# Moving the q, k and v projections and the next batch's transposes within the head steps of a fused attention and expert kernel

**Trace summary.** The page is one execution under the profiler, slowest core; times in us unless marked ns, Lnnn a source line. Parts: engine busy times, 40 slices in busy tenths (PEclk is TensorE's granted clock), DMA queues, the critical chain, the costliest instruction groups (busy, mean ns, idle before and its releaser), DMA issues. The chain is left out here.

```text
span 1575.5 us, 34977 instructions
## 1 busy us (share of the span) xinstructions
PE 1360.9 (86%) x10319; PEld 1084.7 (69%) x10319; DVE 770.0 (49%) x2394; ACT 671.8 (43%) x1636; POOL 702.1 (45%) x1171
## 2 busy tenths in 40 slices
PE   3688898899899788888988988869899899999997
PEld 2466666666666566666666666559788799888886
DVE  2456677677678677667766766621111111111111
ACT  3255555555555455545545555513222222222222
POOL 4234545545545544544544453334443444443433
PEclk9999899899889989989988998969999999999999
DMA  5334544544534544543454444649999999999993
GB/s 123 97 92 121 135 110 123 136 110 127 142 105 128 140 107 117 124 131 102 124 132 114 117 115 110 216 146 322 306 286 303 304 301 346 298 328 308 300 314 86
DMA packets 220189, 281.47 MB, mean 179 GB/s; under 512 B 15472, under 2 KB 189168, under 8 KB 220144
## 3 DMA queue, kind: packets, MB, share of 16 engines
q1 hardware_dynamic: 207856, 262.03, 55.7%
q0 software_dynamic: 12288, 18.88, 5.6%
HBM read 227.90 MB, written 52.43 MB: 178 GB/s over the span
## 5 line engine op out<-in xcount | busy, mean ns | idle before, releaser
L873 DVE TENSOR_REDUCE mx<-sm_ps 128x2 f32<-128x512 f32 x512 | 341.8, 684 | 218.5 <-PE sm_ps L464 217.6
L759 ACT ACTIVATE prob<-st_ps 128x512 f32<-128x512 f32 x512 | 293.0, 593 | 180.9 <-PE st_ps L474 178.8
L464 PE MATMUL sm_ps<-k_stack,q_stack 96*128 96x256 bf16 x1024 | 216.6, 297 | 128.3 <-DMA k_stack<-k_dram 126.9
L1232 POOL DMA_INDIRECT out<-prob,idx_out x64 | 102.9, 1608 | 257.5 <-DMA out<-prob,idx_out 168.6
L464 PEld LDWEIGHTS sm_ps<-k_stack,q_stack 96*128 96x128 bf16 x1024 | 87.5, 104 | 184.1 <-issue 126.0
L474 PE MATMUL st_ps<-q_stack,k_stack 98*128 98x256 bf16 x1024 | 211.1, 290 | 0.7 <-ACT prob L759 0.5
L487 PE MATMUL av_ps<-prob,v_ones 128*32 128x256 f32 x2048 | 161.5, 440 | 0.0
L831 ACT ACTIVATE prob<-sm_ps,b1c 128x128 f32<-128x128 f32 x256 | 73.2, 369 | 185.3 <-PE sm_ps L679 185.3
L831 ACT ACTIVATE prob<-st_ps,b1c 128x128 f32<-128x128 f32 x256 | 73.2, 369 | 179.0 <-PE st_ps L679 179.0
L679 PEld LDWEIGHTS sm_ps<-prob,w1r 128*128 128x128 f32 x1024 | 122.1, 196 | 2.5 <-DVE prob L1046 0.9
L679 PE MATMUL sm_ps<-prob,w1r 128*128 128x128 f32 x1024 | 122.4, 279 | 0.5 <-DVE prob L1046 0.5
(11 more groups left out here) (155 smaller groups left out, 2347.1 us busy)
## 6 DMA issues: line engine op xcount, KB each, us to landing
w1r<-in_L_ffn_w SPq DMA_DIRECT2D x64, 1024.0 KB, 7.6
w2r<-in_L_ffn_w SPq DMA_DIRECT2D x64, 1024.0 KB, 5.7
q_dram<-q_parts SPq DMA_DIRECT2D x32, 384.0 KB, 2.7
k_dram<-k_parts SPq DMA_DIRECT2D x32, 384.0 KB, 2.7
q_stack<-q_dram SPq DMA_DIRECT2D x64, 192.0 KB
k_stack<-k_dram SPq DMA_DIRECT2D x64, 192.0 KB
rows_dram<-rows SPq DMA_DIRECT2D x32, 320.0 KB, 2.3
xb<-in_x SPq DMA_DIRECT2D x32, 256.0 KB, 9.3
```

The costliest lines, as they stand in the source:

```text
L464: last = mm(sm_ps[h % 2][:, t], q_stack[p][0:ROWS, h, t * P:(t + 1) * P], k_stack[p][0:ROWS, h, :], start=True, stop=True)
L759: nc.scalar.activation(prob[quad % 2][:, s % 4], st_ps[s % 2][:], ACT.Exp, scale=float(HD) ** -0.5).then_inc(prob_s, 1)
L873: v.tensor_reduce(mx[b1_.parity][:, :, s], sm_ps[s % 2][:], AX.X, ALU.max).then_inc(mx_s, 1)
L1232: g.indirect_dma_start(out_rows[:, :], bass.IndirectOffsetOnAxis(ap=idx_out[p][:], axis=0), y[p], None, compute_op=ALU.add).then_inc(y_out ...
```

**Timings so far.**

- median of 3 runs: 1587.22 us (1585.11 to 1590.05)
- span of the profiled execution: 1575.5 us
- PE busy, whole span: 1360.9 us (86%)
- DVE, ACT, POOL busy: 770.0, 671.8, 702.1 us
- start of the first head of three batches in a row: 611.2, 641.92, 672.09 us
- PE idle just before the latter two: 4.66, 3.85 us, released by the load of k_stack
- 611.20 to 641.90 us: PE, DVE, ACT, POOL busy: 26.07, 21.36, 16.08, 14.90 us
- granted clock, 617 to 624 us: 1.00
- granted clock, 641.90 to 646.50 us: 0.52

**Task.**

```python
x = x + xattn(layernorm(x), ctx)          # x (32, 256, 256), ctx (32, 256, 192)
x = x + ffn(layernorm(x))                 # 64 experts, top 3, capacity 128

def xattn(x, cond):
    q = (x @ q_w + q_b).reshape(B, N, 16, 16).transpose(0, 2, 1, 3)
    kv = (cond @ kv_w + kv_b).reshape(B, condN, 2, 16, 16)
    k = kv[:, :, 0].transpose(0, 2, 1, 3)
    v = kv[:, :, 1].transpose(0, 2, 1, 3)
    attn = softmax(einsum('bhnd,bhmd->bhnm', q * 16 ** -0.5, k))
    out = einsum('bhnm,bhmd->bhnd', attn, v)
    return out.transpose(0, 2, 1, 3).reshape(B, N, 256) @ proj_w + proj_b
```

**Change tried.** k's three parts are written in reversed order in DRAM, so that both stacks are made of plain loads; before, q's stack used loads that repeat a part. The pairs of parts that are multiplied stay the same six. On every engine the q projection goes from step 4 to step 0, k's from 6 to 3, v's from 11 to 6, the transposes of the second half of the row maxima from 1 to 2, the next batch's ctx transposes from 14 to 11, and its x transposes to step 13, one iteration before they stood at step 0. The waits on wa_ps follow the new order of its users. GpSimd's pieces move with them, and SyncE's list is reordered.

```diff
-Q_RUNS = ((0, 0, 1, 3), (3, 1, 1, 2), (5, 2, 1, 1))
+Q_RUNS = ((0, 0, 3), (3, 0, 2), (5, 0, 1))
-K_RUNS = ((0, 0, 3, 1), (3, 0, 2, 1), (5, 0, 1, 1))
+K_RUNS = ((0, 0, 3), (3, 1, 2), (5, 2, 1))
+Q_ORDER, K_ORDER = (0, 1, 2), (2, 1, 0)
...
-                    src = dram[p][part * HD:(part + parts) * HD, cols]
-                    if times > 1:
-                        src = src.unsqueeze(0).to_broadcast([times, parts * HD, HALF * S])
...
+                if b0.valid:
+                    store_parts(b0, q_dram, q_parts, q1_s, qp_s, q_out)
+                if b2_.valid:
                     load_neg(b2_, 1)
                 if b0.valid:
-                    store_parts(b0, q_dram, q_parts, q1_s, qp_s, q_out)
+                    store_parts(b0, k_dram, k_parts, k1_s, kp_s, k_out)
...
                 if b0.valid:
-                    store_parts(b0, k_dram, k_parts, k1_s, kp_s, k_out)
                     load_q(b0, 0)
+                    load_k(b0, 0)
                 if b1_.valid:
                     load_neg(b1_, 0)
-                if b0.valid:
-                    load_k(b0, 0)
...
# TensorE
-                    if s == 0 and b0.valid:
-                        wait(pe, xn_s, b0.n * NT + NT)
-                        wait(pe, cT_s, b0.n * 4 + 4)
+                    if s == 13 and nxt.valid:
+                        wait(pe, xn_s, nxt.n * NT + NT)
+                        wait(pe, cT_s, nxt.n * 4 + 4)
...
-                    if s == 4 and b0.valid:
+                    if s == 0 and b0.valid:
                         wait(pe, xT_s, b0.n * 2 + 2)
                         wait(pe, xp_s, b0.n + 1)
-                        if b2_.valid:
-                            wait(pe, neg2_s, b2_.n * 2 + 2)
                         project(wq, x_parts, P, q_p)
...
-                    if s == 6 and b0.valid:
+                    if s == 3 and b0.valid:
                         wait(pe, cT_s, b0.n * 4 + 4)
                         wait(pe, cp_s, b0.n * 2 + 2)
-                        wait(pe, qr_s, b0.n * 2 + 2)
+                        if b2_.valid:
+                            wait(pe, neg2_s, b2_.n * 2 + 2)
+                        else:
+                            wait(pe, qr_s, b0.n * 2 + 2)
                         project(wk, c_parts[b0.parity], DC2, k_p)
-                    if s == 11 and b1_.valid:
-                        wait(pe, neg2_s, b1_.n * 2 + 1)
+                    if s == 6 and b1_.valid:
+                        if b0.valid:
+                            wait(pe, kr_s, b0.n * 2 + 2)
...
-                    if s == 14 and nxt.valid:
+                    if s == 11 and nxt.valid:
                         wait(pe, c_in[nxt.parity], (nxt.half + 1) * DMA)
                         if b1_.valid:
-                            wait(pe, v_s, b1_.n + 1)
+                            wait(pe, neg2_s, b1_.n * 2 + 1)
...
-                    if s == 1 and b2_.valid:
+                    if s == 2 and b2_.valid:
                         if b0.valid:
-                            wait(pe, xT_s, b0.n * 2 + 2)
+                            wait(pe, qr_s, b0.n * 2 + 2)
...
                         max_rows(b2_, 1)
...
                     if s == 8 and b1_.valid:
-                        if b0.valid:
-                            wait(pe, kr_s, b0.n * 2 + 2)
...
+                        wait(pe, v_s, b1_.n + 1)
                         max_rows(b1_, 0)
# VectorE
-                    if s == 2 and b2_.valid:
+                    if s == 3 and b2_.valid:
                         neg_second(b2_, 1)
...
-                    if s == 4 and b0.valid:
-                        rest(q1_s, qb, q_parts, qr_s, kp_s, b0.n * 2)
+                    if s == 1 and b0.valid:
+                        rest(q1_s, qb, q_parts, Q_ORDER, qr_s, kp_s, b0.n * 2)
...
-                    if s == 7 and b0.valid:
-                        rest(k1_s, kb, k_parts, kr_s, qp_s, b0.n * 2 + 2)
+                    if s == 4 and b0.valid:
+                        rest(k1_s, kb, k_parts, K_ORDER, kr_s, qp_s, b0.n * 2 + 2)
```

More of the change, by code:

```diff
@@ L332, in load_stack @@
                 settle(sp)
-                for blk, part, parts, times in runs:
-                    src = dram[p][part * HD:(part + parts) * HD, cols]
-                    if times > 1:
-                        src = src.unsqueeze(0).to_broadcast([times, parts * HD, HALF * S])
-                    sp.dma_start(stack[p][blk * HD:(blk + parts * times) * HD, heads, :].rearrange("r h t -> r (h t)"),
-                                 src).then_inc(stack_in[p][hf], DMA)
+                for blk, part, parts in runs:
+                    sp.dma_start(stack[p][blk * HD:(blk + parts) * HD, heads, :].rearrange("r h t -> r (h t)"),
+                                 dram[p][part * HD:(part + parts) * HD, cols]).then_inc(stack_in[p][hf], DMA)
             def load_q(b, hf):
@@ L541, in iteration @@
                         last.then_inc(attT_p, 1)
-                    if s == 6 and b0.valid:
+                    if s == 3 and b0.valid:
                         wait(pe, cT_s, b0.n * 4 + 4)
                         wait(pe, cp_s, b0.n * 2 + 2)
-                        wait(pe, qr_s, b0.n * 2 + 2)
+                        if b2_.valid:
+                            wait(pe, neg2_s, b2_.n * 2 + 2)
+                        else:
+                            wait(pe, qr_s, b0.n * 2 + 2)
                         project(wk, c_parts[b0.parity], DC2, k_p)
-                    if s == 11 and b1_.valid:
-                        wait(pe, neg2_s, b1_.n * 2 + 1)
+                    if s == 6 and b1_.valid:
+                        if b0.valid:
+                            wait(pe, kr_s, b0.n * 2 + 2)
+                        elif b2_.valid:
+                            wait(pe, neg2_s, b2_.n * 2 + 2)
                         for t in range(NT):
@@ L584, in iteration @@
                         last.then_inc(bt_p, 1)
-                    if s == 1 and b2_.valid:
+                    if s == 2 and b2_.valid:
                         if b0.valid:
-                            wait(pe, xT_s, b0.n * 2 + 2)
+                            wait(pe, qr_s, b0.n * 2 + 2)
                         else:
-                            wait(pe, v_s, b2_.n + 1)
+                            wait(pe, neg2_s, b2_.n * 2 + 1)
                         max_rows(b2_, 1)
@@ L597, in iteration @@
                     if s == 8 and b1_.valid:
-                        if b0.valid:
-                            wait(pe, kr_s, b0.n * 2 + 2)
-                        else:
-                            wait(pe, neg2_s, b2_.n * 2 + 2)
+                        wait(pe, v_s, b1_.n + 1)
                         max_rows(b1_, 0)
@@ L743, in neg_first, with first_part @@
                     nc.scalar.activation(neg1[:], wa_ps[0:HALF, 0], ACT.Copy, scale=-1.0).then_inc(neg1_s, 1)
-                def first_part(made, bias, parts, stored, done):
+                def first_part(made, bias, parts, order, stored, done):
                     wait(act, made, b0.n + 1)
@@ L749, in first_part @@
                     for half in range(2):
-                        nc.scalar.activation(parts[:, 0, half, :], wa_ps[:, half], ACT.Identity,
+                        nc.scalar.activation(parts[:, order[0], half, :], wa_ps[:, half], ACT.Identity,
                                              bias=bias[:, half:half + 1]).then_inc(done, 1)
@@ L777, in iteration @@
                                                  bias=neg_top[:, t:t + 1]).then_inc(expl_s, 1)
-                    if s == 4 and b0.valid:
-                        first_part(q_p, qb, q_parts, q_out, q1_s)
+                    if s == 0 and b0.valid:
+                        first_part(q_p, qb, q_parts, Q_ORDER, q_out, q1_s)
                     if s == 6 and b3.valid:
@@ L783, in iteration @@
                         copy(turned[:].rearrange("p t c q -> p t (c q)"), wd_ps[:], attT_s)
-                    if s == 6 and b0.valid:
-                        first_part(k_p, kb, k_parts, k_out, k1_s)
+                    if s == 3 and b0.valid:
+                        first_part(k_p, kb, k_parts, K_ORDER, k_out, k1_s)
                     if s == 8 and b1_.valid:
@@ L809, in iteration @@
                             copy(cT[0:k, c, :], wa_ps[0:k, c], cT_s)
+                    if s == 13 and nxt.valid:
+                        wait(act, xT_p, nxt.n + 1)
+                        wait(act, q_p, nxt.n)
+                        copy(x_parts[:, 0], wa_ps[:], xT_s)
+                        wait(act, xp_s, nxt.n)
+                        copy(xT[:], wa_ps[:], xT_s)
             act.wait_ge(pool_c, 2)
@@ L858, in neg_second, with rest @@
                                            ALU.subtract).then_inc(neg2_s, 1)
-                def rest(first, bias, parts, done, before, count):
+                def rest(first, bias, parts, order, done, before, count):
                     wait(dve, first, b0.n * 2 + 2)
@@ L865, in rest @@
```

(38 more changed lines are left out.)

**Outcome.** New time over old: 1.0374, so slower.

The changed kernel takes 1647.32 us (median of 4 runs, 1638.01 to 1650.31), the one before 1586.16 us (4 runs, 1574.36 to 1590.05): a ratio of 1.0374, with a 95% interval from 1.0322 to 1.0426. It is slower by 3.7%, where 1535 us was forecast. The profiled execution of the kernel before was a short one for it, so the two profiles lie 72 us apart and the medians 61.

The account below looks back on a forecast made before the run. TensorE was taken to bound the attention stage: 24.1 + 1.1 + 1.2 + 1.7 = 28.1 us a batch, 28.8 with leftovers, against 30.5; 1.7 us less for some 30 batches, about 52 us, gives 1535 us, range 1485 to 1578.

Parts of the forecast that it names:

- TensorE bounds the stage: Attention stage: TensorE sets the time; without the k_stack wait and low clock a batch takes about 24.1 us instead of 30.5.
- three new waits of 1.1, 1.2 and 1.7 us: TensorE waits on wa_ps before the q projection (1.1 us), the maxima's transposes (1.2 us) and the k projection (1.7 us).
- the last term of the sum: Per batch, up to 1 us left of the load wait and of the clock loss, taking 28.1 us to 28.8.
- plain q loads move the same bytes, so I count nothing for them: Loads of q's stack: the plain form moves the same bytes as before, so no gain or cost was counted.
- mostly from the batch being longer inside: Time won for k's load comes mostly from a longer batch, since k's store falls hardly earlier than before.
- k's load would gain 1.6 us from its place ahead of the row-maximum loads: SyncE's list: k's load followed k's store by 4.5 us, of which the reordering gives back 1.6.
- k's store would fall near 17 us into the batch: With the three new waits, k's store comes near 17 us into the batch, hardly earlier than before.
- The rival that the forecast named: New waits add 4 us while k's load keeps a 3 us wait and low clock: 1600 us; chance of slower 0.12.

**Why the prediction was wrong.**

The main cause first. The change joins two things of opposite sign. The plain loads, put alone into the kernel before, brought it to 1390.1 us, 196 us less than its 1586.16. The moves of the projections and transposes, which with the order of the stores in SyncE's list are all that stands between that kernel and the changed one at 1647.32 us, cost 257 us. They make TensorE wait three times a batch for wa_ps, the PSUM bank that the projections and transposes share, and for what feeds it (125.2 us over the profile), and let its clock fall to 1.2 GHz behind these waits; between the two profiles TensorE's idle time grows by 125.4 us and the time of its unchanged 10319 matmuls by 134.5 us. With the waits filled with matmuls whose results are overwritten, the clock stayed at 1.00 from 300 to 700 us, and the changed kernel took 1566.01 us, 81 us less. By its profile about 120 of the 134.5 us are the clock.

- That TensorE bounds the stage, and that a batch takes 24.1 us without the wait for k's load and without the low clock: right. The plain loads put alone into the kernel before gave a batch of 24.1 us with TensorE busy in 400.00 of 400 us.
- That three new waits of 1.1, 1.2 and 1.7 us would come, from the shared bank: right in place and in sum. They measured 1.56, 1.26 and 1.31 us on average, 4.1 us together against 4.0 forecast.
- The step that failed, for the side of the outcome: the last term of the sum, 24.1 + 4.0 us and "up to 1 us left" of the load wait and the clock loss, for which 0.7 was put in. It took the low clock for a companion of the one long wait, to leave with it. The load wait did go, but in a batch of the changed kernel TensorE is busy for 28.27 us, 4.2 more than 24.1, and the batch took 33.0 us, not 28.8. The three short waits cost more clock than the long one: matmuls took 77.0 us longer in the kernel before than with the plain loads alone (1360.9 against 1283.9 us), and 134.5 us longer in the changed one. The long wait held part of the low stretch itself (0.58 from 639.00 to 641.90 us, nothing running); the short ones end before the clock falls, and all of the low stretch is then paid in work. By the section "A second HAM failure mode: psum-queue depth-cycling" of the Trainium skill's page "TensorE: Matmul & The Clock Gate", short idles between groups of matmuls, from cycling through PSUM, can make the clock swing between its two levels; this trace agrees, with waits of 1.30 to 1.47 us in one batch and stretches at 0.52 and 0.64 behind the first and the third. Putting the second-half maxima into another bank took out most of two waits, raised the mean clock from 0.88 to 0.97, and brought 1530.22 us.
- The second step that failed: "plain q loads move the same bytes, so I count nothing for them", with the time for k's load said to come "mostly from the batch being longer inside". The form of q's loads was what made k's load late. In the kernel before, they repeated one part of the source three times or two; while they ran the DMA share fell to 0.14, and loads that stood behind them landed late: x's load took 9.3 us and takes 3.5 now, k's came 8.8 us after its issue in one batch (633.13 to 641.92 us) and takes 3.4 now. The repeating loads cut into plain loads of 16 rows, with the same rows read as often, gave 1393.63 us. In the section "Why a DMA increments its semaphore by 16 and not by 1" of its page "DMA: Bandwidth & Descriptors" the Trainium skill has the number of engines of a transfer as the largest one up to 16 that divides the slowest dimension of both sides; for 3 blocks against 48 rows that is 3 engines, and for 2 against 32 it is 2. The trace agrees: behind k's store, q's loads ran with three packets in flight, at a share of 0.17 from 631.80 to 633.00 us.
- This second error did not move the number: the 24.1 us in the sum are a batch without the wait, whatever takes it away. That the wait went as forecast was luck. k's load is now issued 26.0 us into a batch of 33.0; landing after 8.8 us, as in the kernel before, it would have come at 34.8, an estimate from these rows. The moves with the old loads were not run.
- That k's load would gain 1.6 us from its place ahead of the row-maximum loads: of no worth. With that alone the kernel before took 1589.15 us, ratio 0.9949 (0.9881 to 1.0017), with a wait of 127.3 us as before.
- That k's store would fall near 17 us into the batch: it fell at 21.0 us. With the waits filled and the clock at 1.00 it fell at 18.5, so most of the difference is the low clock. It cost nothing, as k's load now lands within its slack.
- The rival that the forecast named, 31 us a batch and 1600 us, had the side right and the reason wrong: it kept a wait of 3 us for k's load, and there is none.

**What to carry to other kernels.**

Before work is moved to give a late transfer more time, look at what stands ahead of it in the same queue: if untouched loads behind it also land late (9.3 us here, for a load that can land in 3.5) and the DMA share is low at that time, the form of an earlier transfer may be at fault; here a better form was worth 196 us, and the new schedule cost time. When the users of one PSUM bank are moved closer together, price each new wait twice, once for its length and once for the matmuls behind it at the low clock; equal idle time doesn't mean equal time. And try the halves of a change apart: here one was worth 196 us and the other cost 257.

**What was not expected of the hardware.**

- Waits of 1.3 to 1.8 us on TensorE, three in a batch, were followed by stretches at the 1.2 GHz level (mean clock 0.52 over 3.5 us, 0.64 over 4.6 us). Adding 1105 matmuls that do nothing useful kept the clock at 1.00 from 300 to 700 us and saved 81 us.
- One form of load, a source of 3 or 2 blocks against 48 or 32 partitions, kept three packets in flight where plain loads fill the engines (share 0.17 against 0.96), and delayed the loads behind it in the queue (9.3 against 3.5 us); cut into twice as many issues for q, the same bytes went through in a kernel of 1393.63 us, against 1390.1 with plain loads.
